# A twelve-stage decoder in one kernel: packed weights fetched a layer at a time, a closed entmax threshold, and values two pairs behind the scores

**Profile.** How to read it: one execution, slowest core, us unless ns; L and a number is a source line. 1 busy time by engine, 2 the same in 40 slices (tenths; PEclk the granted TensorE clock), 3 DMA queues, 4 the chain that set the end, 5 groups by cost and what they waited for, 6 DMA issues and landing times. The chain is left out here.

```text
span 6603.9 us, 76642 instructions
## 1 busy us (share of the span) xinstructions
PE 5732.4 (87%) x28507; PEld 3187.2 (48%) x28507; DVE 3112.6 (47%) x7189; ACT 2231.4 (34%) x3992; POOL 1100.8 (17%) x1534
## 2 busy tenths in 40 slices
PE   6998979997998899999979888877789769975999
PEld 3445644443454455555543355555534347762333
DVE  4663433333664544454435444446555433337653
ACT  2331124442332444444414344431133213322334
POOL 1220000001543233333310033330000000000000
PEclk8997879997998999999989899998889869997999
DMA  0000010000000000000000000000000000000000
GB/s 27 1 0 3 0 33 0 0 0 1 1 0 13 1 1 1 1 1 1 1 14 0 8 1 1 1 5 0 16 4 1 2 13 1 0 26 0 0 1 13
DMA packets 35536, 32.40 MB, mean 5 GB/s; under 512 B 9898, under 2 KB 28291, under 8 KB 34972
## 3 DMA queue, kind: packets, MB, share of 16 engines
q1 hardware_dynamic: 20346, 18.79, 1.0%
q10 hardware_dynamic: 14882, 9.48, 0.5%
HBM read 26.16 MB, written 2.10 MB: 4 GB/s over the span
## 5 line engine op out<-in xcount | busy, mean ns | idle before, releaser
L2469 PE MATMUL expert_sum<-hidden,w 128*128 128x512 f32 x1536 | 827.5, 622 | 32.2 <-DVE hidden L2623 31.8
L2623 DVE TENSOR_TENSOR hidden<-hidden,weight_wide 128x512 f32<-128x512 f32 (+1 forms) x736 | 508.0, 692 | 644.1 <-ACT hidden L2548 633.6
L2548 ACT ACTIVATE hidden<-hidden_up,b 128x512 f32<-128x512 f32 x576 | 395.9, 687 | 683.6 <-PE hidden_up L2450 683.5
L2450 PE MATMUL hidden_up<-tokens_T,w 128*128 128x512 f32 x1152 | 602.1, 605 | 0.0
L2469 PEld LDWEIGHTS expert_sum<-hidden,w 128*128 128x128 f32 x1536 | 269.5, 192 | 352.4 <-issue 247.6
L1648 ACT ACTIVATE probs_T<-scores_T 128x1024 f32<-128x1024 f32 (+1 forms) x256 | 236.0, 922 | 353.2 <-PE scores_T L1636 352.3
L2450 PEld LDWEIGHTS hidden_up<-tokens_T,w 128*128 128x128 f32 x1152 | 222.4, 195 | 275.1 <-issue 250.4
L794 ACT ACTIVATE probs_T<-scores_T 128x1536 f32<-128x1536 f32 x128 | 185.8, 1451 | 409.4 <-PE scores_T L776 409.4
L726 DVE TENSOR_REDUCE negmax<-work 128x4 f32<-128x1024 f32 (+1 forms) x192 | 233.2, 1219 | 155.0 <-PE work L717 154.8
L2615 DVE TENSOR_TENSOR hidden<-hidden_up,gate 128x512 f32<-128x512 f32 (+1 forms) x224 | 154.7, 690 | 307.8 <-ACT gate L2543 307.4
L1688 PE MATMUL values<-probs_T,V 128*64 128x256 f32 (+1 forms) x2048 | 251.7, 366 | 50.4 <-ACT attn_out_T L1717 48.6
(11 more groups left out here) (434 smaller groups left out, 10756.5 us busy)
## 6 DMA issues: line engine op xcount, KB each, us to landing
w<-L_ffn_W_dram SPq DMA_DIRECT2D x2, 2048.0 KB
out_dram<-X SPq DMA_DIRECT2D x1, 2048.0 KB, 8.7
sel_f<-c_sel_dram SPq DMA_DIRECT2D x1, 1024.0 KB
w<-L_ffn_sW_dram ACTq DMA_DIRECT2D x2, 512.0 KB
wq<-L_xattn_Wq_dram SPq DMA_DIRECT2D x2, 512.0 KB
wkv<-L_xattn_Wkv_dram ACTq DMA_DIRECT2D x1, 1024.0 KB
w_raw<-L_ffn_gate_up_proj_dram ACTq DMA_DIRECT2D x2, 512.0 KB
w_gate<-n_kernel_gating_EDF_dram SPq DMA_DIRECT2D x1, 1024.0 KB
```

Of the source, the lines that this page charges most:

```text
L2450: nc.tensor.matmul(m.up_banks[j % 4][0:x.rows, :], x.up, mine, start=True, stop=True).then_inc(sem.hidden_full, 1)
L2469: nc.tensor.matmul(m.y_banks[g % 2][:, :], x.down, hidden[0:x.rows, j % RING, :], start=c == 0 and down_bias is None, stop=c == N - 1).the ...
L2548: nc.scalar.activation(hidden[0:x.rows, j % RING, :], m.up_banks[j % 4][0:x.rows, :], x.act, bias=0.0 if x.bias is None else x.bias).then_ ...
L2623: nc.vector.tensor_tensor(own, own, wide[0:x.rows, n % 3, :], ALU.mult).then_inc(sem.scaled, 1)
```

**Old kernel.**

| what | value |
|---|---|
| median of 3 executions | 6606.08 us (6604.91 to 6615.39) |
| the profiled execution, its span | 6605.78 us, 6603.9 us |
| mean granted TensorE clock | 0.919 |
| busy: TensorE, VectorE, ScalarE, GpSimd | 5732.4, 3112.6, 2231.4, 1100.8 us |
| read from HBM | 26.16 MB |
| TensorE waits for the load before the first transpose: L0_xattn, L2_xattn, L2_attn, L1_ffn | 7.4, 8.3, 8.3, 15.3 us |
| TensorE waits for the normalised tokens, L224 (`xn`), L2400 (`tokens_normalised`) | 125.1 us in 24 (longest 25.0), 76.9 us in 16 (longest 23.1) |
| granted clock from 1590 to 1690 us, TensorE busy in it | 0.63, 66.7 of 100 us |

**Task.**

```python
for layer in (L0, L1, L2, L3):
    x = x + attn(norm(x))          # L0, L1: 16 heads of 8; L2: 16 heads of 64, one shared K and V; L3: linear attention
    x = x + xattn(norm(x), ctx)    # L0, L2: 16 heads of 8; L1, L3: 16 heads of 64
    x = x + ffn(norm(x))           # a router, 8 experts (L0 has 2 shared ones besides)

# the router of L3_ffn: entmax with alpha = 1.5, its threshold found by bisection
xs = 0.5 * logits                                          # 8 per token
tau_lo, width = max(xs) - 1, (max(xs) - 8 ** -0.5) - (max(xs) - 1)
f_lo = sum(clip(xs - tau_lo, 0) ** 2) - 1
repeat:                                                    # the kernel before: 25 times
    width = width / 2
    tau = tau_lo + width
    f = sum(clip(xs - tau, 0) ** 2) - 1
    tau_lo = where(f * f_lo >= 0, tau, tau_lo)
w = clip(xs - tau, 0) ** 2
w = w / sum(w)
```

**Patch.** The host lays out the weights of each stage as one array of 128 rows, transposed and padded where the kernel had done that; the context comes transposed too. `Held` owns the tile of a stage. At the start of each layer SyncE issues one transfer for each of its three stages (L1_ffn alone is fetched at its own start), and `begin`, in place of `load_and_turn`, waits for the stage's own semaphore.

The bisection of L3_ffn is replaced by a closed form: for each logit the set of logits not below it gives a mean and a variance, from these a threshold, and the least mean whose set fits is kept; GpSimd takes one inverse square root. In the causal `Wide` stage (L2_attn) the values of pair t-2 are formed in tick t, and ScalarE copies those of pair t-3; the last copy comes at the end of the last tick.

```diff
+class Held:
+    def fetch(self):
+        nc.sync.dma_start(self.tile[:, :], m.t[stage + "_weights"]).then_inc(self.arrived, 16)
+        if stage == "L1_xattn":
+            nc.sync.dma_start(self.mask[:, :], m.t["L1_xattn_masks"]).then_inc(self.arrived, 16)
+        return self
...
-def load_and_turn(m, loads, turns=(), extra=None):
+def begin(m, held=None, turns=(), extra=None):
...
-            pe.wait_ge(sem.loaded, 16 * len(loads))
+            if held:
+                held.wait(pe)
...
 class Wide:
+        self.behind = 2 if causal else 1
...
         if n >= 3:
-            act.wait_ge(m.sem.sums_done, n - 2)
+            act.wait_ge(m.sem.pv_done if self.causal else m.sem.sums_done, n - 2)
...
-                    if 1 <= t <= heads.PAIRS:
-                        heads.pe_values(pe, order, k, bi, t - 1)
+                    if heads.behind <= t < heads.PAIRS + heads.behind:
+                        heads.pe_values(pe, order, k, bi, t - heads.behind)
...
-                    if t >= 2:
-                        heads.act_values(act, order, k, bi, t - 2)
+                    if t > heads.behind:
+                        heads.act_values(act, order, k, bi, t - heads.behind - 1)
                     if t < heads.PAIRS:
                         heads.act_probs(act, k, t)
...
+                def tail(k, bi, seq, t):
+                    if heads.causal and t == heads.TICKS - 1:
+                        heads.act_values(act, order, k, bi, heads.PAIRS - 1)
...
     def entmax(...):
-        for _ in range(25):
...
+        link(nc.vector.tensor_tensor(pairs, other, mine, ALU.is_ge))
+        yield
+        nc.vector.tensor_reduce(inv, pairs, AX.X, ALU.add)
+        link(nc.vector.tensor_tensor(least, pairs, other, ALU.mult))
+        link(nc.vector.reciprocal(inv, inv))
+        yield
+        nc.vector.tensor_tensor(pairs, least, other, ALU.mult)
+        link(nc.vector.tensor_reduce(mean, least, AX.X, ALU.add))
+        link(nc.vector.tensor_tensor(mean, mean, inv, ALU.mult))
+        yield
+        link(nc.vector.tensor_reduce(rest, pairs, AX.X, ALU.add))
...
+        nc.vector.tensor_reduce(one[:, :], t, AX.X, ALU.max).then_inc(sem.ms_ready, 1)
+        yield
+        yield
+        dve.wait_ge(sem.rms_ready, s + 1)
...
-        for layer in LAYERS:
+        for first in range(0, len(LAYERS), 3):
+            with ExitStack() as layer:
+                held = {stage: Held(m, layer, stage) for stage in LAYERS[first:first + 3] if stage not in ALONE}
...
+                for stage in held:
+                    held[stage].fetch()
```

More of the change, by code:

```diff
@@ L128, in end_stage, with __init__, __getitem__, wait @@
     m.nc.all_engine_barrier(sems_to_clear=m.sem_range)
-def load_and_turn(m, loads, turns=(), extra=None):
+class Held:
+    def __init__(self, m, ctx, stage):
+        nc = m.nc
+        self.fields, width = FIELDS[stage]
+        self.arrived = m.arrived[stage]
+        self.tile = ctx.enter_context(nc.sbuf_tensor(m.unique(stage + "_weights"), [P, width], F32))
+        self.m, self.stage, self.count = m, stage, 1
+        if stage == "L1_xattn":
+            self.mask = ctx.enter_context(nc.sbuf_tensor(m.unique("masks8"), [P, B * SC + B], U8))
+            self.count = 2
+    def fetch(self):
+        m, nc, stage = self.m, self.m.nc, self.stage
+        nc.sync.dma_start(self.tile[:, :], m.t[stage + "_weights"]).then_inc(self.arrived, 16)
+        if stage == "L1_xattn":
+            nc.sync.dma_start(self.mask[:, :], m.t["L1_xattn_masks"]).then_inc(self.arrived, 16)
+        return self
+    def __getitem__(self, name):
+        rows, at, shape = self.fields[name]
+        n = int(np.prod(shape))
+        got = self.tile[0:rows, at:at + n]
+        if len(shape) == 2:
+            return got.rearrange("p (a b) -> p a b", b=shape[1])
+        if len(shape) == 3:
+            return got.rearrange("p (a b c) -> p a b c", b=shape[1], c=shape[2])
+        return got
+    def wait(self, eng):
+        eng.wait_ge(self.arrived, 16 * self.count)
+def begin(m, held=None, turns=(), extra=None):
     nc, sem = m.nc, m.sem
     end_stage(m)
[L136 to L140, removed]
+    with nc.Block() as block:
         @block.scalar
         def _(act):
-            for dst, src in loads[1::2]:
-                nc.scalar.dma_start(dst, src).then_inc(sem.loaded, 16)
-            act.wait_ge(sem.loaded, 16 * len(loads))
+            if held:
+                held.wait(act)
         @block.tensor
         def _(pe):
-            pe.wait_ge(sem.loaded, 16 * len(loads))
+            if held:
+                held.wait(pe)
             for n, (src, dst) in enumerate(turns):
@@ L167, in _ @@
                 nc.vector.memset(dst, value)
-            dve.wait_ge(sem.loaded, 16 * len(loads))
+            if held:
+                held.wait(dve)
             for n, (src, dst) in enumerate(turns):
@@ L891, in self_attention_small @@
         heads = Narrow(m, sb, float(HD) ** -0.5)
[L892 to L895, removed]
+        if ternary:
+            raw, raw_out, gain = held["qkv"], held["out"], held["gain"]
+            wide_out = sb("wout_wide", [P, 2, P], F32)
+            Wqkv, Wo = sb("wqkvT", [P, 1, width], F32), sb("wout", [P, 2, D], F32)
+            turns = [(raw[0:P, 0, :], Wqkv[:, 0, 0:P]), (raw[0:width - P, 1, :], Wqkv[:, 0, P:width])]
+        else:
+            Wqkv, Wo = held["qkv"], held["out"]
         qkv = sb("qkv", [P, NB, QT, width], F32)
@@ L918, in widen @@
                     raw_out[:, 0, :].rearrange("p (u i a e) -> p u i a e", u=2, a=2, e=HD)[:, :, :, c])
-        load_and_turn(m, loads, turns, extra=widen)
-        load_and_turn(m, [], [(wide_out[:, u, :], Wo[:, u, :]) for u in range(2)])
+        if ternary:
+            begin(m, None, turns, extra=widen)
+            begin(m, None, [(wide_out[:, u, :], Wo[:, u, :]) for u in range(2)])
+        else:
+            begin(m, held, extra=widen)
         cos, sin = (m.rope_cos, m.rope_sin) if not ternary else (m.rope_cos, m.rope_sin_back)
@@ L1176, in self_attention_small, with ternary_weights @@
         narrow_pipeline(m, emit)
-def ternary_weights(m, sb, loads, raws):
+def ternary_weights(m, sb, held, raws):
     nc, sem = m.nc, m.sem
@@ L1218, in shape, with cross_attention @@
                 link(nc.vector.tensor_copy(w, q))
-    load_and_turn(m, loads, (), extra=shape)
-def cross_attention(m, hd, prepare, causal=False, step=2, table=None, router=None):
+    begin(m, held, extra=shape)
+def cross_attention(m, hd, held, prepare, causal=False, step=2, table=None, router=None):
     nc, sem = m.nc, m.sem
@@ L1242, in cross_attention @@
         if router is not None:
-            rcol = sb("router_col", [P, 1], F32)
+            rcol, before = held["router"], held["before"]
             rwide = sb("router_wide", [P, P], F32)
-            before = sb("before", [P, QT, S], F32)
             rows = sb("router_rows", [P, S], F32)
@@ L1415, in cross_attention, with L0_xattn @@
         pipeline(m, emit)
-def L0_xattn(m, t):
+def L0_xattn(m, held):
     nc, sem = m.nc, m.sem
-    R = 16
     def prepare(sb, w):
[L1423 to L1439, removed]
+        w.q, w.k, w.v, w.o = (held[x] for x in ("q", "k", "v", "o"))
+        w.bq, w.bk, w.bv, w.bo = (held["b" + x] for x in "qkvo")
+        a, bT = held["a"], held["bT"]
+        dsts = [w.q, w.k, w.v, w.o[:, 0, :]]
+        begin(m, held)
         with nc.Block() as block:
@@ L1454, in prepare @@
         end_stage(m)
[L1456 to L1474, removed]
@@ L1477, in L3_xattn @@
-def L3_xattn(m, t):
-    nc = m.nc
-    def prepare(sb, w):
[L1481 to L1495, removed]
+    cross_attention(m, 8, held, prepare, causal=True, step=4)
@@ L1498, with L2_xattn, L3_xattn, prepare @@
+def L2_xattn(m, held):
+    def prepare(sb, w):
+        w.q, w.k, w.v, w.o = (held[x] for x in ("q", "k", "v", "o"))
+    cross_attention(m, 8, held, prepare, step=4, table=held["factors"], router=True)
+def L3_xattn(m, held):
+    def prepare(sb, w):
+        w.q, w.k, w.v, w.o = (held[x] for x in ("q", "k", "v", "o"))
+        w.bq, w.bk, w.bv, w.bo = (held["b" + x] for x in "qkvo")
+        begin(m, held)
+    cross_attention(m, 64, held, prepare, step=2)
 class Wide:
@@ L2096, in wide_attention, with L1_xattn @@
     wide_pipeline(m, emit)
-def L1_xattn(m, t):
+def L1_xattn(m, held):
     nc = m.nc
@@ L2137, in extra @@
             heads.fill_pick(link)
-        load_and_turn(m, loads, (), extra=extra)
+        begin(m, held, extra=extra)
         rq, rk = vec[:, 4:5], vec[:, 5:6]
@@ L2508, in _ @@
                     nc.gpsimd.tensor_tensor(rstd[:, :], rstd[:, :], m.minus_half[:, 0:T], ALU.pow).then_inc(sem.rstd_ready, 1)
+                    routing.pool(pool, s)
             @block.scalar
@@ new lines, in entmax @@
+    def entmax(self, dve, link, s, logits, w):
+        nc, sem = self.m.nc, self.m.sem
+        shape = [P, self.T, 8, 8]
```

(209 more changed lines are left out.)

231 lines of the change are left out of this document (30 added, 201 removed).

**Predicted.** TensorE was taken to bound the kernel, with 5732 us of matmul in a span of 6604. Savings of 90 + 5 + 40 + 6 + 42 + 25 = 208 us, plus some 12 for the clock, gave 6385 us, likely 6335 to 6440.

**Outcome.** Run time went down by 2.9%.

The changed kernel takes 6418.26 us (median of four, 6401.41 to 6423.74); the kernel before took 6605.49 (6602.85 to 6615.39). The ratio is 0.971, with a 95% interval of 0.9689 to 0.973: 187 us less, against 220 forecast (6605 to 6385), and inside the range of 6335 to 6440. The profiled execution is the fastest of the four: it took 6401.41 us, its span is 6399.7, so that the two profiles differ by 204 us. Another measurement of both kernels gave 205 us (6613.37 to 6407.99).

A forecast was written before the change was run, and what follows sets the result against it.

The forecast's parts named there:

- The lag: L2_attn, values formed two pairs behind the scores: almost nothing, as ScalarE's copy of the values before keeps its place.
- The first routing weights: L3_ffn: the longest wait, 54.6 us for 25 halvings of the first tokens, becomes 13 us, so 42 less.
- The later halvings: L3_ffn, later tokens: halvings sit between VectorE's products; of the 31.8 us waiting for hidden, 25 go.
- Loads and turning together: Stage starts: 90 us from loads ahead, 5 from stages still waiting, 40 from L1_ffn's transposes, 6 from L2_xattn's router load.
- The estimate of 15 us for each load: L1_xattn, L2_ffn and L3_xattn: loads hidden in waits for the first normalised tokens, estimated at 15 us each.
- the router's own load: L2_xattn: the separate load of the router's weights goes, some 6 us.
- The clock: Whole kernel: shorter stops keep the granted clock up, said to be 0.63 where L1_xattn starts; some 12 us.
- The way to a slower time: First stages wait for their layer's queue, about 25 us four times; lag costs 1 us in 128 pairs: 6614 us, slower 0.03.

**Why the prediction was right, and where it was not.**

The largest single cause is the closed threshold in L3_ffn: with the bisection put back alone the kernel took 6504.0 us where the changed one took 6408.0, so 96 us hang on it (85 to 88 in the stage's own length), nearly half of the gain. The other half is the weights. The packed layout with the transposes left out is worth 77 us: the kernel that had only that took 6533.7 where the one before took 6610.7. Fetching ahead is worth 38: with each stage's packed weights fetched at its own start the kernel took 6446.4. The lag of two pairs can't be seen in the whole (6411.0 without it). 96 + 77 + 38 = 211, and the changed kernel, measured again, was 205 below the one before (6613.4 to 6408.0).

- The first routing weights. The forecast was that TensorE's wait of 54.6 us for the 25 halvings of the first tokens in L3_ffn falls to 13, worth 42. It fell to 13.8. Right.
- The later halvings. The forecast took 25 us, from the 31.8 us that TensorE is shown waiting for `hidden`. They gave 48. The step that failed is taking the waits for the whole cost: a tick with a halving (from one of VectorE's products to the next) lasts 2.58 us on VectorE against 1.72 of products on TensorE that follow each other without a stop, and each stop also shows as longer products and not as a wait (545.1 us of TensorE's busy time against 529.5 for the same 1320 products at the same granted clock of 0.96). The stage's length from the first routing weights on, 600.1 us with the halvings and 552.5 without, holds both.
- Loads and turning together. The forecast was 90 + 5 + 40 + 6 = 141 us; the openings of the stages fell by 118 (315.8 to 197.3). (An opening runs from a stage's last product to the next stage's first turning of tokens.) The estimate of 15 us for each load in the three stages that turn nothing was too high: their openings fell by 11.6 (L1_xattn), 12.3 (L2_ffn) and 6.1 (L3_xattn), 30 in place of 45. Much of an opening is not load: with the weights there beforehand these three still last 13.4, 10.8 and 9.4 us, and L3_xattn's was 15.5 in all before. In L2_xattn 8.3 for the load and 6 for the router's own load were forecast, and transposes besides, but its opening fell by 7.4 (18.7 to 11.3). What is ahead and what is packed were also not told apart: of the 118, 47 are the fetching ahead and 71 the layout, which leaves the transposes out and makes a transfer itself shorter (L0_ffn's load took 19.6 us from its first issue to its first use before and 15.4 packed; its opening went from 31.7 us to 25.6 by packing alone, and to 11.1 by being ahead).
- L1_ffn, the one mixture whose load is not ahead, still gained 21 us: its 37 transposes, which had filled 15.5 us, and a part of its load.
- The lag. The forecast was almost nothing for forming the values of L2_attn two pairs behind the scores, because ScalarE's copy of the values before keeps its place in the tick. In the main that held: TensorE waits 44.4 us for the copy where it waited 48.6. But the stage is 6 to 10 us shorter with the lag (653.6 to 656.7 us in four profiles, 662.7 and 663.5 in two without it), which the forecast put at almost nothing; 4 of it are the copy's waits.
- The clock. The forecast gave 12 us to a granted clock that stays up, and named 0.63 at the start of L1_xattn. That reading was wrong: the stretch, 1590 to 1690 us, is the start of L1_attn, a first stage whose load is not ahead. The mean did rise, 0.919 to 0.926, but in the first profile L1_attn ran 565.4 us at 0.83 where it had run 551.9 at 0.85, and a second profile of the same kernel ran it in 554.9 at 0.85. Such chance is as large as the term, and no run shows the term by itself. It hides part of the gain in the first profile: 118 in the openings, 85 to 88 in L3_ffn and 6 to 10 by the lag would be 209 to 216, and 204 were measured.
- The way to a slower time, each first stage waiting for all that its layer has queued, did not come: the openings of L1_attn, L2_attn and L3_attn are 29.2, 13.8 and 10.0 us, and 28.2, 13.7 and 9.8 with nothing queued behind their own load.

So the total came out near the forecast partly by luck, because two misses of 23 us went opposite ways: the later halvings gave more, the openings less.

**What to carry to other kernels.**

A chain of many short dependent operations on VectorE between its products costs more than the waits that name it: compare the tick of VectorE (chain and product) with the tick of TensorE, and count the products that each stop makes longer. Before a load is put ahead, look at what else fills the opening of its stage; and first see what a host-side layout does, since here 71 of the 118 us in the openings came without any fetching ahead. A gain of less than 10 us in one stage of a long kernel is read from that stage in several profiles and not from the total.

**What the runs showed of the hardware.**

L1_attn gained nothing from the packed load, though its weights arrive at its start in one transfer. The first operation on them is a cast on VectorE, and beside it GpSimd fills a buffer. The kernel before:

```profile
1579.82 6.04 POOL L162 MEMSET V<- 128x5120 f32 x9 [314.39 <-POOLq L128]
...
1583.50 0.76 DVE L1201 CAST wb<-wqkv_raw 128x128 bf16<-128x128 f32 x1 [5.49 <-DMA gain<-L_attn_q_gain_dram]
```

The changed kernel:

```profile
1546.33 6.03 POOL L191 MEMSET V<- 128x5120 f32 x9 [312.71 <-POOLq L128]
1546.73 4.04 DVE L1212 CAST wb<-L_attn_weights 128x128 bf16<-128x128 f32 x1 [3.60 <-DMA L_attn_weights<-L_attn_weights_dram]
```

The first of the nine fills lasts 4.37 us. In both kernels the cast ends 4.44 us after that fill began, 0.76 us long when it came late and 4.04 when it came early; with the fetch at the stage's own start it lasted 3.07 and ended as the fill did, and in all seven profiles it ends 0.08 us after the fill. The same cast of the next weights takes 0.22. So the cast seems to wait for the fill, and the load was not what bound it. The opening follows the fill: it began 2.5 us after the last addition to `X` in the kernel before, 2.9 with the fetch at the stage's own start and 3.9 in the changed kernel, and the opening lasted 27.9, 28.2 and 29.2 us. A fill of another size or place was not tried.

The Trainium skill, "SBUF — State Buffer", section "Who interferes with whom", says that VectorE in a mode that uses two ports, which a cast may enter, and GpSimd take a shared pair of ports by an exclusive lock, and that the later one waits for the whole instruction of the first. The casts agree in that each ends with the fill that had begun before it.

The granted clock at the start of a stage is not a fixed thing. TensorE's stretch at 1.2 GHz at the start of L1_attn was 112.6 us in two profiles and 82 to 85 in five; in the second profile of the changed kernel TensorE was busy for 38.3 of 80 us there. L0_attn took 522 to 527 us in three profiles, with 46 us at 1.2 GHz after its first 50 us, and 540.6 to 543.9 in four, with 74 to 79 us. Kernels with the same code in these stages stand on both sides, so these lengths differ by 10 to 22 us from one execution to another without any change.
